# Narrow cross-attention: one block for normalisation, projections and values, inputs loaded during the stage before, unguarded loop placed first

### What is the reference?

```python
x = x + g_xattn[0] * attention_0(x, ctx)     # 16 heads of 64, over context and x
x = x + g_ffn[0] * lora_ffn(layernorm(x))    # 256 -> 1024 -> 256
z = layernorm(x)                             # narrow attention begins here
q, k, v = z @ Wq + bq, ctx @ Wk + bk, ctx @ Wv + bv
p = softmax(split(q) @ split(k).T / sqrt(16))
x = x + g_xattn[1] * (merge(p @ split(v)) @ Wo + bo)
x = x + g_ffn[1] * local_transformer(layernorm(x))   # 2 layers
```

### What was edited?

- Context, the three weights and the biases of the projections are loaded by the feed-forward's DMA queue, behind its own loads.
- Statistics, normalisation, transposes, projections and values stand in one block. K, which doesn't depend on x, is projected first; the transposes of x are placed between units of K and Q. The ring of projection banks goes from 6 to 4, and a bank comes free when VectorE has made the low part from it.
- ScalarE writes the high part straight from PSUM and squares that; VectorE makes the low part in one operation, where it had two. V and the ones are cleared by GpSimd, which also scales Wq.
- The peak of the lengths is reduced between two additions of V, not after them all.
- The probabilities lie in the buffers of the context and the weights.
- The usual form of the attention loop is the first arm of TensorE's branch, the guarded form the second.

```diff
+                prefetch(sp)
...
+class ContextInputs:
+
+
+
+    def __init__(self, nc, m, own, sources):
+        sb = lambda n, s: own.enter_context(nc.sbuf_tensor(f"c_{n}", s, fp32))
+        self.sources = sources
+        self.cT, self.w = sb("cT", [P, DK * CTX]), sb("wqkv", [P, 3, DK, D])
+        self.bqk, self.bv = sb("bqk", [P, 2, 2]), sb("bv", [P, D])
+        self.loaded = m.sem("c_loaded")
+        self.LOADED = 6 * 16
+
+    def load(self, sp):
+        ctxT_d, wq_d, wk_d, wv_d, bqk_d, bv_d = self.sources
+        sp.dma_start(self.cT[:].rearrange("p (k n) -> p k n", k=DK), ctxT_d).then_inc(self.loaded, 16)
+        for i, w_d in enumerate((wq_d, wk_d, wv_d)):
+            sp.dma_start(self.w[:, i], w_d).then_inc(self.loaded, 16)
+        sp.dma_start(self.bqk[:], bqk_d).then_inc(self.loaded, 16)
+        sp.dma_start(self.bv[:], bv_d.partition_broadcast(P)).then_inc(self.loaded, 16)
...
-                layernorm_transposed(nc, m, "c_ln", m.X, xT, 0, 4, loads=loads)
...
+                K_UNITS = [(1, j, c0, min(BANK, CTX - c0)) for j in range(2) for c0 in range(0, CTX, BANK)]
+                Q_UNITS = [(0, j, c0, BANK) for c0 in range(0, S, BANK) for j in range(2)]
+                units = K_UNITS + Q_UNITS
+                NK, NU, NV = len(K_UNITS), len(units), -(-CT // 2)
+                RING, TURN_BANK, LENGTHS_AT = 4, 4, 2
...
-                        for qk, n_used in ((1, NU // 2), (0, NU)):
...
+                        for qk, n_done in ((1, NK), (0, NU)):
+                            sp.wait_ge(low_done, n_done)
+                            parts, kept = (k_parts, kept_k) if qk else (q_parts, kept_q)
+                            sp.dma_start(parts[0], hi[qk][:]).then_inc(kept, 16)
+                            sp.dma_start(parts[1], lo[qk][:]).then_inc(kept, 16)
+                            sp.wait_ge(kept, 32)
+                            for h in range(2):
+                                if qk:
+                                    load_k(sp, h)
+                                else:
+                                    load_q(sp, h)
...
+                    @block.gpsimd
+                    def _(pool):
+                        pool.wait_ge(ci.loaded, ci.LOADED)
+                        nc.gpsimd.tensor_scalar(w[:, 0], w[:, 0], SCALE, None, ALU.mult).then_inc(wq_scaled, 1)
+                        nc.gpsimd.memset(head_ones[:], 0.0).then_inc(v_cleared, 1)
+                        nc.gpsimd.memset(V[:], 0.0).then_inc(v_cleared, 1)
+                        pool.wait_ge(v_cleared, 2)
+                        nc.gpsimd.memset(V[:, :, :, CH_D:CH_D + 1], 1.0).then_inc(v_cleared, 1)
...
+                        def project(us):
+
+                            for u in us:
+                                qk, j, c0, n = units[u]
+                                if qk == 0:
+                                    pe.wait_ge(x_moved, c0 // BANK + 1)
+                                    pe.wait_ge(wq_scaled, 1)
+                                if u >= RING:
+                                    pe.wait_ge(low_done, u - RING + 1)
+                                src = cT if qk else xT
+                                for k in range(DK):
+                                    last = nc.tensor.matmul(m.PS[:, u % RING, 0:n], w[:, qk, k, j * P:(j + 1) * P],
+                                                            src[:, k, c0:c0 + n], start=(k == 0), stop=(k == DK - 1))
+                                last.then_inc(projected, 1)
...
+                        pe.wait_ge(ci.loaded, ci.LOADED)
+                        project(range(0, NK - 2))
+                        turn_group(0)
+                        project(range(NK - 2, NK))
+                        turn_group(1)
+                        for g in range(4):
+                            project(range(NK + 2 * g, NK + 2 * g + 2))
+                            if g + 2 < 4:
+                                turn_group(g + 2)
+                        for v in range(NV):
+                            if v == LENGTHS_AT:
+                                lengths()
+                            values(v)
...
-                            for dst, func, sem in ((squares, ACT.Square, squared), (full, ACT.Identity, acted)):
-                                nc.scalar.activation(dst[qk][:, j, c0:c0 + n], m.PS[:, u % RING, 0:n], func,
-                                                     bias=bqk[:, qk, j:j + 1], scale=1.0 if qk else SCALE).then_inc(sem, 1)
...
+                                nc.scalar.activation(hi[qk][:, j, c0:c0 + n], m.PS[:, u % RING, 0:n], ACT.Identity,
+                                                     bias=bqk[:, qk, j:j + 1]).then_inc(acted, 1)
+                                act.wait_ge(acted, u + 1)
+                                nc.scalar.activation(squares[qk][:, j, c0:c0 + n], hi[qk][:, j, c0:c0 + n],
+                                                     ACT.Square).then_inc(squared, 1)
...
+                        nc.scalar.preload_act_table(ACT.Sqrt)
+                        act.wait_ge(ci.loaded, ci.LOADED)
+                        take(range(0, 3))
+                        act.wait_ge(root_wanted, 1)
+                        nc.scalar.activation(work[:, 7, :], work[:, 6, :], ACT.Sqrt).then_inc(root_done, 1)
+                        nc.scalar.preload_act_table(ACT.Exp)
+                        take(range(3, NK - 2))
+                        move_group(0)
+                        take(range(NK - 2, NK))
+                        move_group(1)
+                        for g in range(4):
+                            take(range(NK + 2 * g, NK + 2 * g + 2))
+                            if g + 2 < 4:
+                                move_group(g + 2)
...
+                        def low(us):
+
+                            for u in us:
+                                qk, j, c0, n = units[u]
+                                dve.wait_ge(acted, u + 1)
+                                nc.vector.scalar_tensor_tensor(
+                                    out=lo[qk][:, j, c0:c0 + n], in0=m.PS[:, u % RING, 0:n], scalar=bqk[:, qk, j:j + 1],
+                                    in1=hi[qk][:, j, c0:c0 + n], op0=ALU.add, op1=ALU.subtract).then_inc(low_done, 1)
...
+                        statistics()
+                        low(range(0, 3))
+                        dve.wait_ge(root_done, 1)
+                        chain(nc.vector.reciprocal(m.rstd[:], work[:, 7, :]))
+                        stage(0)
+                        low(range(3, NK - 2))
+                        stage(1)
+                        low(range(NK - 2, NK))
+                        nc.vector.tensor_scalar(bqk[:, 0, :], bqk[:, 0, :], SCALE, None, ALU.mult).then_inc(bq_scaled, 1)
+                        stage(2)
+                        dve.wait_ge(bq_scaled, 1)
+                        low(range(NK, NK + 2))
+                        stage(3)
+                        low(range(NK + 2, NU))
+                        dve.wait_ge(v_cleared, 3)
...
-                            nc.vector.tensor_copy(hi[qk][:, j, cols], full[qk][:, j, cols]).then_inc(split_hi, 1)
-                            dve.wait_ge(split_hi, u + 1)
-                            nc.vector.tensor_tensor(lo[qk][:, j, cols], full[qk][:, j, cols], hi[qk][:, j, cols],
-                                                    ALU.subtract).then_inc(used, 1)
...
+                            if v == LENGTHS_AT + 1:
+                                dve.wait_ge(normed, 1)
+                                nc.vector.tensor_reduce(peaks[:], m.PS[:, 6:8, :], AX.X, ALU.max).then_inc(peaked, 1)
...
-            probs = [si(f"probs{i}", [P, 2 * BANK]) for i in range(4)]
+            probs = [ci.cT[:, i * 2 * BANK:(i + 1) * 2 * BANK] for i in range(3)]
+            probs.append(ci.w[:, 0:2].rearrange("p i k d -> p (i k d)"))
...
                     HEAD_PAIRS = CH_HEADS // 2
                     pe.wait_ge(rows_in, 128)
-                    with pe.If(bits > SAFE_BITS):
+                    with pe.If(bits <= SAFE_BITS):
+                        for n in range(3):
+                            score(0, n, first=True)
+                        for i in range(HEAD_PAIRS):
+                            turn = pair(i, first=i == 0, last_pair=i == HEAD_PAIRS - 1)
+                        turn(1, CH_HEADS - 1)
+                    with pe.Else():
                         take_maxima(0)
                         for n in range(3):
                             score(0, n, first=True)
@@ -1815,12 +1954,6 @@
                         with pe.Fori(0, HEAD_PAIRS - 2) as j:
                             pair(j + 1, guarded=True)
                         turn = pair(HEAD_PAIRS - 1, last_pair=True)
-                        turn(1, CH_HEADS - 1)
-                    with pe.Else():
-                        for n in range(3):
-                            score(0, n, first=True)
-                        for i in range(HEAD_PAIRS):
```

(148 more changed lines are left out.)

### Where does the old version spend its time?

How to read it: one execution, slowest core, us unless ns; L and a number is a source line. 1 busy time by engine, 2 the same in 40 slices (tenths; PEclk the granted TensorE clock), 3 DMA queues, 4 the chain that set the end, 5 groups by cost and what they waited for, 6 DMA issues and landing times. The chain is left out here.

```text
span 3140.3 us, 71631 instructions
## 1 busy us (share of the span) xinstructions
PE 2917.2 (93%) x29570; PEld 1453.8 (46%) x29570; DVE 2243.9 (71%) x2829; ACT 1942.9 (62%) x2643; POOL 511.4 (16%) x569
## 2 busy tenths in 40 slices
PE   5999999999999999999999797899996997989979
PEld 3444444444444444444445455222223766556755
DVE  6888888888889888888878876100006886768866
ACT  5665656656656656566556523799994766247742
POOL 0000000000001000000000010200002773347710
PEclk8999999999999999999999888999998999999999
DMA  2000000000000000000000002211101000100000
GB/s 80 8 2 7 4 2 9 2 5 5 2 7 4 2 7 3 2 4 2 2 2 2 32 1 82 69 28 28 34 22 52 11 11 20 41 14 18 5 1 27
DMA packets 30101, 51.69 MB, mean 16 GB/s; under 512 B 6135, under 2 KB 22602, under 8 KB 28618
## 3 DMA queue, kind: packets, MB, share of 16 engines
q1 hardware_dynamic: 29770, 46.91, 4.8%
HBM read 41.04 MB, written 5.83 MB: 15 GB/s over the span
## 5 line engine op out<-in xcount | busy, mean ns | idle before, releaser
L771 ACT ACTIVATE a_probs<-PS 128x1024 f32<-128x1024 f32 x928 | 950.1, 1025 | 570.7 <-PE PS L524 564.0
L537 PE MATMUL PS<-a_probs,a_V 64*64 64x512 f32 x7424 | 981.2, 590 | 5.7 <-DVE a_heads_outT L958 4.6
L1018 DVE TENSOR_TENSOR a_prob_sums<-a_prob_sums,a_probs 128x1024 f32<-128x1024 f32 x512 | 628.6, 1228 | 109.8 <-ACT a_probs L771 84.6
L1015 DVE SCALAR_TENSOR_TENSOR a_prob_sums<-a_probs,a_valid,a_prob_sums 128x1024 f32<-128x1024 f32 x384 | 508.7, 1325 | 74.0 <-ACT a_probs L771 60.4
L524 PE MATMUL PS<-a_Q_hi,a_K_hi 64*64 64x512 f16 x3712 | 386.4, 381 | 5.6 <-ACT a_probs L771 4.9
L1836 ACT ACTIVATE c_probs<-PS 128x1024 f32<-128x1024 f32 (+1 forms) x416 | 382.6, 1082 | 8.7 <-PE PS L1755 7.1
L524 PE MATMUL PS<-a_Q_hi,a_K_lo 64*64 64x512 f16 x3712 | 383.5, 378 | 2.3 <-issue 2.3
L524 PE MATMUL PS<-a_Q_lo,a_K_hi 64*64 64x512 f16 x3712 | 383.2, 377 | 0.0
L537 PEld LDWEIGHTS PS<-a_probs,a_V 64*64 64x64 f32 x7424 | 290.1, 133 | 167.5 <-issue 22.5
L67 POOL CAST a_heads_hi<-a_heads_outT 128x512 f16<-128x512 f32 x31 | 49.6, 1601 | 1443.7 <-DVE a_heads_outT L974 1443.7
L524 PEld LDWEIGHTS PS<-a_Q_hi,a_K_hi 64*64 64x64 f16 x3712 | 118.7, 106 | 262.3 <-issue 257.5
(11 more groups left out here) (352 smaller groups left out, 4501.1 us busy)
## 6 DMA issues: line engine op xcount, KB each, us to landing
c_Qop<-q_part SPq DMA_DIRECT2D x96, 64.0 KB, 2.3
c_Kop<-k_part SPq DMA_DIRECT2D x96, 50.0 KB, 2.0
d_raw<-in_l1f_w_dram SPq DMA_DIRECT2D x18, 256.0 KB, 3.2
d_tables<-in_rotary_dram SPq DMA_DIRECT2D x2, 2048.0 KB, 10.8
X<-in_x_dram SPq DMA_DIRECT2D x2, 1024.0 KB, 9.8
out_dram<-X SPq DMA_DIRECT2D x8, 256.0 KB, 2.1
c_cT<-in_ctxT_dram SPq DMA_DIRECT2D x1, 1601.0 KB, 6.4
a_probs<-in_ctx_dram SPq DMA_DIRECT2D x3, 512.0 KB, 5.3
```

Of the source, the lines that this page charges most:

```text
L537: last = nc.tensor.matmul(m.PS[64 * h:64 * h + 64, PVB + g, :], V[e][rows, s, 64 * h:64 * h + 64], probs[n % 4][rows, h * BANK:(h + 1) * B ...
L771: nc.scalar.activation(probs[n % 4][:], m.PS[:, b0:b0 + 2, :].rearrange("p b c -> p (b c)"), ACT.Exp).then_inc(exped, 1)
L1015: nc.vector.scalar_tensor_tensor(out=sums, in0=new, scalar=valid[:, s:s + 1], in1=sums, op0=ALU.mult, op1=ALU.add).then_inc(summed, 1)
L1018: nc.vector.tensor_tensor(sums, sums, new, ALU.add).then_inc(summed, 1)
```

### How long did it take before?

| | us |
|---|---|
| time, median of 3 runs (lowest, highest) | 3140.16 (3136.67, 3142.35) |
| the profiled execution: its time, its span | 3142.05, 3140.3 |
| feed-forward's last write of x ends; statistics of the narrow attention begin | 1915.0; 1915.35 |
| first projection on TensorE | 1932.89 |
| first score matmul | 1981.32 |
| last matmul of the attention loop (final transposes begin) | 2368.05 |
| busy over the span: TensorE, VectorE, ScalarE, GpSimd | 93%, 71%, 62%, 16% |

### What was expected?

From the narrow attention's statistics to its first score, a chain where nothing overlaps was taken as the limit, TensorE idling 12.2 us. Bound about 12 us earlier, branch zero net: 3140.2 - 12 = 3128 us, range 3120 to 3135.

### Faster or slower?

The kernel now needs 0.6% less time.

The changed kernel takes 3122.5 us (median of 6 runs, 3118.09 to 3125.93); the kernel before took 3140.8 us in the same comparison (6 runs, 3136.67 to 3143.79). The ratio is 0.994 with a 95% interval of 0.9928 to 0.9953, that is 14.8 to 22.6 us less. The profiled execution's span is 3122.6 us, where it was 3140.3.

What follows compares the result with a forecast made beforehand.

Steps and rivals of the forecast that it cites:

- the main mechanism: Narrow attention's start: with context loaded early, K's 11.4 us run beside the statistics; the bound comes about 12 us earlier.
- its own parts, 10 and 1.3: Before the bound: Q ends near 1948, 10 us less; from there to the bound about 14 us, where it took 15.3.
- The sum inside the block: TensorE before Q's end: K 11.4, transposes 5.9, Q 14.0, about 31 us, plus 1.5 us for a stall.
- a stall of 1.5 us: Projections, ring of four: the fifth unit waits for VectorE, busy with the statistics; 1.5 us added.
- the four groups of transposes: TensorE's transposes in the block before the bound, counted as 5.9 us.
- From Q's end to the bound: Stretch after Q: about 14 us, where it took 15.3, with the peak reduced between the additions of V.
- the two jumps: TensorE's jumps over the guarded form: the attention's start gains about 6 us, the loop's end loses about 6; zero net.

### Why was the prediction right in time, and which term was wrong?

The forecast was 3128 us, about 12 us less, with a range of 3120 to 3135; the kernel takes 3122.5 us, 18.3 us less. The direction and the main mechanism were right, the gain came out half as large again, and one term was mis-sized.

- **The main cause: K is projected while VectorE still works out the statistics, because its context is already there.** From the first statistics to the bound the kernel took 57.99 us before and takes 46.55 now, 11.4 less; 12 had been forecast (its own parts, 10 and 1.3, add up to 11.3). With the loads put back to the block's start, K waited 10.0 us into the block, the bound came after 54.85 us, and the whole kernel took 3132.5 us. So the early load carries 8.3 to 10 us of the gain. The rest of the block's change carries about 3: 1.4 up to the end of Q, and 1.7 after it, where TensorE no longer waits for the peak of the lengths.
- **The sum inside the block held, in part by luck.** Forecast were 31 us of TensorE work and a stall of 1.5 us, so that Q would end 32.6 us into the block; it ends 33.0 us into it (1938.59 + 7.03 - 1912.64). But errors cancelled: the four groups of transposes took 4.2 us where 5.9 were counted, K took 13.5 (5.78 + 5.40 + 2.27) where 11.4 were counted, 1.7 of that for a lower granted clock after the stall, and the stall itself, on the ring of four banks, took 2.36. From Q's end to the bound 14 us were forecast and 13.6 measured; it had been 15.3.
- **The term that was wrong: the two jumps were counted as +6 and -6, so zero net.** TensorE's jump over the guarded form at the start cost 7.1 us, and it is gone: the first score and VectorE's first copy of values, its first work in the attention, now start within 0.01 us of each other. But the jump that takes its place at the end of the loop lengthens the idle time only from 1.07 to 3.30 us, by 2.2 and not by 6. The net is 4.9 us less, or 4.2 with the 0.65 us by which the transposes behind the longer idle time ran longer (granted clock 0.61 there, and 0.69 in the kernel before; with the arms put back it was 1.00, so this part varies from trace to trace). With the order of the arms alone put back in the changed kernel, the first score again came 6.97 us after VectorE, the idle time at the end fell to 1.08 us, and the kernel took 3128.47 us (3124.91 to 3128.96), where 3128 had been forecast.
- **Why a jump over the guarded form costs 7 us in one place and about 3 in another.** A 1536 KB load of later weights was issued as the attention began, beside the jump at the start. One packet of 0.02 MB passed on the instruction queue at 1978.8 to 1979.2, among the last packets of that load, and the first score followed 2.1 to 2.5 us later. With only the load moved behind the first pair of heads, in the kernel before, the packet came at 1971.2, and TensorE started 3.26 us after VectorE in place of 7.12. At the end of the loop no data moves; one instruction packet passes within the 3.30 us of idle time. The 3.26 us less the 1.07 that were idle there anyway are 2.2, which is what the end grew by. The error was to carry a cost read under DMA traffic to a place without it.

The Trainium skill states on the page "Runtime: NRT & Kernel Launch", section "Instruction fetch mechanics", that a taken branch to a target outside the instruction buffer's window forces a DMA fetch of the target page before execution goes on. The trace agrees: one instruction packet of 0.02 MB, and the first matmul 2.1 to 2.5 us after it at the start of the loop.

The feed-forward's 3.7 us less can't be put down to the change. Among the six kernels traced its length goes from 123.68 to 127.39 us, and in one with the feed-forward code and loads of before it is 124.07. The terms of the change itself add up to 15.7 to 16.3 us (11.4 + 7.1 - 2.2, with or without the 0.65 us of the final transposes), inside the interval of 14.8 to 22.6 us. Part of what the median's 18.3 has beyond that may be the clock: in the trace of the kernel with the arms put back, TensorE ran K at the full clock after the stall, and the same block took 44.86 us (1959.79 - 1914.93), 13.1 less than before; with that the terms would come to 17.4 to 18.0. How often either happens is not shown. The order of the arms alone, in the kernel before, moved the median by 2.2 us only (interval 0 to 6); its share of 4.2 to 4.9 us rests on the traces and on the run with the order put back. A kernel without the guarded arm, which would show the jump at the end by itself, was not run.

### What carries over to other kernels?

Where the first matmuls of a stage don't depend on the stage before, have their operands loaded during that earlier stage: here the block's new order and shorter steps gave 3 us by themselves, and 8 to 10 more once the data was there. When a branch is reordered, price the jump at each place by the DMA traffic at that place, and look at the instruction queue's packets to see when the code came. A large load that nobody needs soon should not be issued at the moment of a jump: moving it here took 3.9 us off the jump's wait.

### What did the runs show of the hardware that was not expected?

- The same jump's wait was 7.12 us with 1536 KB moving and 3.26 us with the load moved away; in both, some 2.1 to 2.5 us pass from the code's packet to the first matmul. At the end of the loop in the changed kernel the packet passes at 2347.8 and the first transpose follows 3.0 us later.
- The same instructions after the same idle time got a different clock. After a wait of 2.36 us the eight matmuls of two K units took 5.40 us in the changed kernel and 3.70 us with the arms put back:

```profile
1923.07 3.70 PE L1634 MATMUL PS<-c_cT,c_wqkv 128*128 128x512 f32 x8 [2.36 <-DVE c_kl L1769]
```

In both kernels the granted clock had been 1.00 up to the wait and in it. The stretches behind it in the two kernels, in the order named:

```profile
1920.79:1926.02 5.23, 5.23 (x8) 2.17 (x9) 3.75 (x9) 2.74 (x5) 0.00 (x0) 0.67 0.01 2
```

```profile
1923.07:1928.30 5.23, 5.23 (x18) 2.83 (x19) 4.43 (x11) 4.20 (x8) 0.00 (x0) 1.00 0.01 2
```

The granted clock was 0.67 in the one, so partly at the lower level of 1.2 GHz, and 1.00, the upper level of 2.4 GHz, in the other. That is 1.7 us which a single trace would put down to the code. It is also what parts the two blocks as a whole, 46.55 and 44.86 us from the first statistics to the bound.
